# Attention scores as three fp16 products instead of one fp32 product

### Which function is being tuned?

```python
# x: (4, 1024, 256) fp32, ctx: (4, 77, 256) fp32; 16 heads of d_k = 16
x = x + attn0(layernorm(x), ctx, ctx)            # changed
x = x + product_key_experts(layernorm(x))        # 64 x 64 experts, top 8 of 8 heads
x = x + attn1(layernorm(x), ctx, ctx, mask)      # changed; rotary embedding, mask
x = x + routed_experts(layernorm(x))             # 8 experts, top 1

scores = jnp.einsum('bhqd,bhkd->bhqk', Q, K) / jnp.sqrt(jnp.float32(16))
attn = softmax(scores)                           # attn1: masked, Q and K rotated first
out = jnp.einsum('bhqk,bhkd->bhqd', attn, V)
```

### What was edited?

Keys are divided by a unit per partition (the largest absolute key over 8) and split into a high fp16 half and a low one. The query is multiplied by the same unit, rounded to fp16 by ScalarE (`q_hi`), and VectorE computes the rest (`q_lo`) from PSUM. A score group is the sum of three fp16 products, low by high, high by high and high by low, instead of one fp32 product.

```diff
-        keys_bd = sb("keys_bd", [P, DC, B, HU, SK])
+        keys_bd = sb("keys_bd", [P, DC, 2, B, HU, SK], F16)
-        qT = sb("qT", [P, 2, DC, P])
+        q_hi, q_lo = sb("q_hi", [P, 2, DC, P], F16), sb("q_lo", [P, 2, DC, P], F16)
 # TensorE, scores(j, p, k)
                 if k == 0:
-                    pe.wait_ge(q_copied, j + 1)
+                    pe.wait_ge(q_low, j + 1)
...
-                pe.matmul(bank, qT[:, p, k // 2, :], keys_bd[:, k // 2, j // TPB, (k % 2) * GRP:(k % 2 + 1) * GRP, :],
-                          start=(mask is None), stop=True).then_inc(s_ready, 1)
+                for n, (q_part, part) in enumerate(((q_lo, 0), (q_hi, 0), (q_hi, 1))):
+                    last = pe.matmul(bank, q_part[:, p, k // 2, :],
+                                     keys_bd[:, k // 2, part, j // TPB, (k % 2) * GRP:(k % 2 + 1) * GRP, :],
+                                     start=(mask is None and n == 0), stop=(n == 2))
+                last.then_inc(s_ready, 1)
 # TensorE, step, ahead of the query's product
-                        pe.wait_ge(q_copied, i + 2)
+                        pe.wait_ge(q_low, i + 2)
 # ScalarE: setup, and step
+            def spread_keys():
+                act.wait_ge(key_split, DC)
+                for h in range(HU):
+                    act.activation(keys_bd[:, 0, 0, :, h, :], k_hi[:, 0], ACT.Copy, scale=bm[:, h:h + 1]).then_inc(keys_spread, 1)
-                    act.activation(qT[:, c % 2], ps_q[:, 0], ACT.Copy).then_inc(q_copied, 1)
+                    act.activation(q_hi[:, c % 2], ps_q[:, 0], ACT.Copy, scale=k_unit[:, 0:1]).then_inc(q_copied, 1)
 # VectorE
+            def low(j, p):
+                if not inside(j):
+                    return
+                dve.wait_ge(q_copied, j + 1)
+                dve.scalar_tensor_tensor(q_lo[:, p], turned_q if rope else ps_q[:, 0], k_unit[:, 0:1], q_hi[:, p],
+                                         ALU.mult, ALU.subtract).then_inc(q_low, 1)
 # VectorE, setup: per half c of the keys, a product with the block mask for each of 4 batches ...
-                    for b in range(B):
-                        last = dve.tensor_tensor(keys_bd[:, c, b], rk[:, b].unsqueeze(1).broadcast_to([P, HU, SK]),
-                                                 bm[:].unsqueeze(2).broadcast_to([P, HU, SK]), ALU.mult)
 # ... becomes maxima, unit, high and low halves, and 24 copies by head
+                dve.tensor_reduce(k_max[:, c:c + 1], k32[c], AX.X, ALU.max, apply_absolute_value=True).then_inc(key_fit, 1)
...
+                dve.tensor_scalar(k_hi[:, c].rearrange("p b k -> p (b k)"), k32[c], k_fit[:, 0:1], None, ALU.mult).then_inc(key_split, 1)
...
+                dve.scalar_tensor_tensor(k_lo[:, c].rearrange("p b k -> p (b k)"), k32[c], k_fit[:, 0:1],
+                                         k_hi[:, c].rearrange("p b k -> p (b k)"), ALU.mult, ALU.subtract).then_inc(key_split, 1)
...
+            for c, part, src in ((0, 1, k_lo), (1, 0, k_hi), (1, 1, k_lo)):
+                for h in range(HU):
+                    dve.tensor_scalar(keys_bd[:, c, part, :, h, :], src[:, c], bm[:, h:h + 1], None, ALU.mult).then_inc(key_split, 1)
 # VectorE, step
                 less_max(i + 1, (c + 1) % 2, 3)
                 bias(i + 3, t + (c + 3) // 2, (c + 3) % 2)
+                low(i + 2, c % 2)
                 if inside(i):
                     dve.wait_ge(av_ready, i + 1)
```

More of the change, by code:

```diff
@@ L34 @@
 PH, NKEYS, TOPK = 8, 64, 8
+KS = 8.0
 E8, CAP = 8, N // 8
@@ L133, in attention @@
         wq, wo = (sb(n, [P, DC, DR]) for n in ("wq", "wo"))
-        keys_bd = sb("keys_bd", [P, DC, B, HU, SK])
+        keys_bd = sb("keys_bd", [P, DC, 2, B, HU, SK], F16)
+        k_hi, k_lo = sb("k_hi", [P, DC, B, SK], F16), sb("k_lo", [P, DC, B, SK], F16)
+        k_max, k_unit, k_fit = sb("k_max", [P, DC + 1]), sb("k_unit", [P, 1]), sb("k_fit", [P, 1])
         vals = sb("vals", [SK, B, H, DK + 1])
@@ L156, in attention @@
             cos, sin = sb("cos", [P, TPB, DK // 2]), sb("sin", [P, TPB, 2, DK // 2])
-            rk = sb("rk", [P, B, SK])
+            rk = sb("rk", [P, DC, B, SK])
             rt = sb("rt", [P, 2, H, 2, DK // 2])
@@ L184, in attention @@
         proj_ready, proj_used, setup_done = (sem(n) for n in ("proj_ready", "proj_used", "setup_done"))
+        key_fit, key_split, keys_spread, q_low = (sem(n) for n in ("key_fit", "key_split", "keys_spread", "q_low"))
         zeroed, spread, spread_too = sem("zeroed"), sem("spread"), sem("spread_too")
@@ L357, in _ @@
                 pe.wait_ge(setup_done, 1)
+                pe.wait_ge(keys_spread, HU)
             def scores(j, p, k):
@@ L467, in _ @@
                 scale_act(act)
+            def spread_keys():
+                act.wait_ge(key_split, DC)
+                for h in range(HU):
+                    act.activation(keys_bd[:, 0, 0, :, h, :], k_hi[:, 0], ACT.Copy, scale=bm[:, h:h + 1]).then_inc(keys_spread, 1)
+            if not route:
+                spread_keys()
             if fresh:
@@ L498, in step @@
                     act.wait_ge(qT_ready, i + 3)
-                    act.activation(qT[:, c % 2], turned_q, ACT.Copy).then_inc(q_copied, 1)
+                    if isinstance(i, int) and i == -2:
+                        act.wait_ge(key_fit, DC + 3)
+                    act.activation(q_hi[:, c % 2], turned_q, ACT.Copy, scale=k_unit[:, 0:1]).then_inc(q_copied, 1)
                 exps(i + 1, (c + 1) % 2, 1)
@@ L572, in rotate @@
                                   ALU.add).then_inc(rotated, 1)
+            def low(j, p):
[4 more added lines that the diff above has]
+                                         ALU.mult, ALU.subtract).then_inc(q_low, 1)
             n, m = 0, 0
+            k32 = []
             if not fresh:
@@ L592, in _ @@
                     dve.wait_ge(proj_ready, n + 1)
-                    if c:
-                        dve.wait_ge(keys_turned, m)
                     cos_b = cos_k[:].unsqueeze(1).broadcast_to([P, B, SK])
@@ L598, in _ @@
                     k1 = ps_s[:, (n + 1) % 2, 0:B * SK].rearrange("p (b k) -> p b k", b=B)
-                    dve.tensor_tensor(rk[:], k0, cos_b, ALU.mult).then_inc(proj_used, 1)
+                    dve.tensor_tensor(rk[:, c], k0, cos_b, ALU.mult).then_inc(proj_used, 1)
                     dve.wait_ge(proj_ready, n + 2)
@@ L603, in _ @@
                     dve.wait_ge(proj_used, n + 2)
-                    dve.tensor_tensor(rk[:], rk[:], tmp, ALU.add).then_inc(keys_turned, 1)
+                    dve.tensor_tensor(rk[:, c], rk[:, c], tmp, ALU.add).then_inc(keys_turned, 1)
                     m += 1
@@ L607, in _ @@
                     n += 2
+                    k32.append(rk[:, c].rearrange("p b k -> p (b k)"))
                     if route and c == 0:
@@ L610, in _ @@
                         bias(0, 0, 0)
-                    if route and c == 1:
-                        rotate(0, 0)
-                        bias(1, 0, 1)
-                    for b in range(B):
-                        last = dve.tensor_tensor(keys_bd[:, c, b], rk[:, b].unsqueeze(1).broadcast_to([P, HU, SK]),
-                                                 bm[:].unsqueeze(2).broadcast_to([P, HU, SK]), ALU.mult)
-                    last.then_inc(keys_turned, 1)
-                    m += 1
@@ L619, in _ @@
                 else:
                     dve.wait_ge(proj_ready, n + 1)
[L621 to L626, removed]
-                    n += 1
+                    k32.append(ps_s[:, n % 2, 0:B * SK])
@@ new lines, in _ @@
+                    n += 1
+                dve.tensor_reduce(k_max[:, c:c + 1], k32[c], AX.X, ALU.max, apply_absolute_value=True).then_inc(key_fit, 1)
+            dve.wait_ge(key_fit, DC)
+            dve.tensor_reduce(k_max[:, DC:DC + 1], k_max[:, 0:DC], AX.X, ALU.max).then_inc(key_fit, 1)
+            dve.wait_ge(key_fit, DC + 1)
+            dve.tensor_scalar(k_unit[:], k_max[:, DC:DC + 1], 1e-30, 1.0 / KS, ALU.max, ALU.mult).then_inc(key_fit, 1)
+            dve.wait_ge(key_fit, DC + 2)
+            dve.reciprocal(k_fit[:], k_unit[:]).then_inc(key_fit, 1)
@@ new lines, in _ @@
+            dve.wait_ge(key_fit, DC + 3)
+            for c in range(DC):
+                dve.tensor_scalar(k_hi[:, c].rearrange("p b k -> p (b k)"), k32[c], k_fit[:, 0:1], None, ALU.mult).then_inc(key_split, 1)
+            if route:
+                rotate(0, 0)
+            dve.wait_ge(key_split, DC)
+            for c in range(DC):
+                dve.scalar_tensor_tensor(k_lo[:, c].rearrange("p b k -> p (b k)"), k32[c], k_fit[:, 0:1],
+                                         k_hi[:, c].rearrange("p b k -> p (b k)"), ALU.mult, ALU.subtract).then_inc(key_split, 1)
@@ L628, in _ @@
+            if not rope:
+                dve.sem_inc(proj_used, DC)
+            dve.wait_ge(key_split, 2 * DC)
+            for c, part, src in ((0, 1, k_lo), (1, 0, k_hi), (1, 1, k_lo)):
+                for h in range(HU):
```

(5 more changed lines are left out.)

### What did one profiled run look like?

The page is one execution under the profiler, slowest core; times in us unless marked ns, Lnnn a source line. Parts: engine busy times, 40 slices in busy tenths (PEclk is TensorE's granted clock), DMA queues, the critical chain, the costliest instruction groups (busy, mean ns, idle before and its releaser), DMA issues. The chain is left out here.

```text
span 1821.3 us, 45934 instructions
## 1 busy us (share of the span) xinstructions
PE 1678.7 (92%) x17752; PEld 1400.0 (77%) x17752; DVE 1411.9 (78%) x5177; ACT 519.7 (29%) x901; POOL 133.4 (7%) x181
## 2 busy tenths in 40 slices
PE   3999998689999999999999999999978899999568
PEld 2888887468888888888888888888866688787445
DVE  5677775878888888888888888888882888888744
ACT  1444442531231122123112212311201344343212
POOL 2000000000000000000000000000001111132234
PEclk7999997799999999999999999999978999999879
DMA  8211113000110110101010000000001122231131
GB/s 272 67 52 50 47 47 125 18 8 2 30 32 2 31 31 11 23 31 30 4 31 27 3 25 25 26 2 13 14 13 45 43 74 88 67 107 63 58 115 58
DMA packets 67358, 82.37 MB, mean 45 GB/s; under 512 B 16315, under 2 KB 59013, under 8 KB 66646
## 3 DMA queue, kind: packets, MB, share of 16 engines
q1 hardware_dynamic: 55286, 58.53, 11.0%
q0 software_dynamic: 7712, 16.88, 3.1%
q10 hardware_dynamic: 4160, 4.19, 0.7%
HBM read 59.32 MB, written 25.30 MB: 46 GB/s over the span
## 5 line engine op out<-in xcount | busy, mean ns | idle before, releaser
L930 PE MATMUL pe_ps_o<-pe_up,pb_hid 128*128 128x256 f32 x2048 | 450.7, 381 | 1.4 <-DVE pb_hid L1172 1.4
L930 PEld LDWEIGHTS pe_ps_o<-pe_up,pb_hid 128*128 128x128 f32 x2048 | 389.1, 191 | 53.3 <-DVE pb_hid L1172 1.6
L1012 ACT ACTIVATE pb_hid<-pe_ps_h,pe_back 128x512 f32<-128x512 f32 x256 | 175.8, 687 | 417.9 <-PE pe_ps_h L907 417.9
L907 PE MATMUL pe_ps_h<-pe_x_hi,pe_down_hi 128*128 128x256 f16 x1024 | 281.1, 275 | 1.1 <-ACT pb_hid L1012 1.1
L907 PE MATMUL pe_ps_h<-pe_x_lo,pe_down_hi 128*128 128x256 f16 x1024 | 279.9, 273 | 0.0
L907 PE MATMUL pe_ps_h<-pe_x_hi,pe_down_lo 128*128 128x256 f16 x1024 | 279.8, 273 | 0.0
L1172 DVE TENSOR_TENSOR pb_hid<-pb_hid,pe_ps_w 128x512 f32<-128x512 f32 x256 | 164.4, 683 | 100.9 <-PE pe_ps_w L920 100.4
L396 PEld LDWEIGHTS a_ps_v<-a_vals_bd,a_pT 128*128 128x128 f32 x1280 | 186.1, 191 | 31.4 <-issue 2.6
L396 PE MATMUL a_ps_v<-a_vals_bd,a_pT 128*128 128x136 f32 (+1 forms) x1280 | 191.3, 281 | 0.3 <-ACT a_pT L475 0.2
L920 PEld LDWEIGHTS pe_ps_w<-pe_cols,pe_rows 64*128 64x128 f16 x8192 | 132.1, 97 | 68.8 <-issue 68.8
L372 PE MATMUL a_ps_s<-a_keys_bd,a_qT 128*128 128x308 f32 (+1 forms) x512 | 177.5, 429 | 3.0 <-DVE a_pr L550 2.5
(11 more groups left out here) (226 smaller groups left out, 2332.7 us busy)
## 6 DMA issues: line engine op xcount, KB each, us to landing
slots_d<-in_blank SPq DMA_DIRECT2D x8, 520.0 KB, 10.1
a_x_all<-in_x ACTq DMA_DIRECT2D x4, 1024.0 KB, 14.5
a_xa<-in_x POOLq DMA_DIRECT2D x32, 128.0 KB, 2.3
a_xr<-in_x SPq DMA_DIRECT2D x32, 128.0 KB, 2.1
pb_hid<-in_down SPq DMA_DIRECT2D x1, 4096.0 KB, 18.4
x<-a_xo SPq DMA_DIRECT2D x32, 128.0 KB, 1.7
pe_x<-x SPq DMA_DIRECT2D x16, 256.0 KB, 6.9
pe_up<-in_up SPq DMA_DIRECT2D x1, 4096.0 KB, 12.4
```

The lines of the kernel that those rows point to most:

```text
L907: last = pe.matmul(ps_h[:, g % 2, j, :], w_part[:, c, f, :], x_part[:, p, c, :], start=(c == 0 and n == 0), stop=(c == DC - 1 and n == 2))
L930: last = pe.matmul(ps_o[:, q, :], hid[:, p, f, q * P:(q + 1) * P], up[:, f, :], start=(f == 0), stop=(f == NF - 1))
L1012: act.activation(hid[:, p, 2 * g:2 * g + 2, :], ps_h[:, g % 2], ACT.Gelu, scale=back[:, 0:1]).then_inc(hid_ready, 1)
```

### How long did it take before?

| what | value |
|---|---|
| time, median of 3 runs | 1821.79 us (1821.77 to 1823.28) |
| the profiled execution: time, span | 1823.0 us, 1821.3 us |
| TensorE busy | 1678.7 us (92%) |
| VectorE busy | 1411.9 us (78%) |
| ScalarE busy | 519.7 us (29%) |
| score products (fp32), x512 | 177.5 us busy, 429 ns mean |
| row maxima of the scores, x256 | 121.3 us busy, 474 ns mean |
| stretch 135 to 180 us (first attention) | TensorE 45.00 of 45 us, VectorE 32.72, clock 1.00 |
| stretch 1500 to 1545 us (second attention) | TensorE 45.00 of 45 us, VectorE 37.45, clock 1.00 |

### Faster or slower?

New time over old: 1.024, so slower.

The kernel became slower: 1866.32 us median of 4 runs (1864.47 to 1866.80), against 1822.53 us of the kernel before, timed alongside; ratio 1.024, 95% interval 1.0227 to 1.0253.

A forecast was written before the change was run, and what follows sets the result against it. The prediction took TensorE to set the pace in both attentions: 1822 us plus 34 (15 + 19) for the steps plus 5 for setup gave 1861, lowered to 1858 for tiles with routing work; range 1838 to 1872 us.

The forecast's parts named there:

- The gain of the products: In each score group, three two-byte products take about 0.39 us instead of 0.52: 0.13 us less, 0.5 us per tile.
- The in-order wait: TensorE's first group of the next tile waits for VectorE's low half: 0.98 us new delay per tile, first attention 0.47 net.
- The chain up to the start of the low half: From the fourth group's start: scores done at 0.55 us, VectorE's maximum until 1.1, subtraction until about 1.5.
- handover: From the low half's end on VectorE, 1.92 us, to TensorE's first group of the next tile, about 1.96 us.
- The second attention: The mask's bias joins the same chain, about 0.1 us more: 0.6 us net per tile, 19 us over 31 steps.
- The setup of the keys: Ahead of each attention's first scores, maxima, splits and scaled copies replace eight products of 5.71 us: 2 to 4 us more.
- the allowance for tiles in which the routing already holds TensorE up: Some tiles where VectorE's routing work already delays TensorE should lose less: 1858 us said instead of the summed 1861.
- The opposite case: Low half in time, no wait; TensorE keeps 0.5 us in each of 64 tiles, less setup: 1795 us; faster 0.07.

### Why was the prediction right, and where a term was mis-sized?

**The main cause.** TensorE executes in order, and the change puts VectorE's low half of the query (`q_lo`) between the last score group of one tile and the first of the next: the low half stands in VectorE's program behind the last group's maximum and subtraction. TensorE therefore waits about 1.25 us in a step of the first attention and 1.12 us in an ordinary one of the second: 66.4 us over the 56 steps from 60 to 300 and from 1445 to 1720 us. Moving the low half ahead of the last group's maximum, and nothing else, took the kernel from 1866.3 to 1820.6 us, 0.17% below the kernel before. Taking the wait alone out of the first attention (its low product read the high half instead) shortened that attention's step from 8.59 to 7.91 us, against 7.86 before.

That VectorE's instructions go in strict order is also what the Trainium skill states (PSUM — Partial Sum Buffer, section "Engine vs sequencer instructions": the queues of ScalarE, VectorE and GpSimd are "strict FIFO", and matmuls start and complete in program order). The traces agree: moving one line of VectorE's program moved TensorE's first product from 2.27 to 0.86 us behind the last group's start.

**The gain of the products: right.** Three fp16 products were forecast at 0.39 us a group against 0.52 of the fp32 one; the trace after shows 0.39. That is 0.13 us less TensorE work in each of 256 groups, 33 us in all. TensorE's busy time fell by 32 us, but that agreement is partly luck: with the low half moved ahead and the same products it fell by only 22 us (1656.9 against 1678.7), so busy time does not measure the products alone. The Trainium skill says that a true fp32 product takes four passes through the array (FP8 and Floating Point Precision, section "TensorE Precision Notes"); 0.52 us against 0.13 for one fp16 product of the same 308 columns agrees. The prediction called the fp32 product two passes, after its two records, which changed no number in it.

**The in-order wait: right in mechanism, too small in the first attention.** Forecast was that the next tile's first group would begin 1.96 us behind the start of the last group; measured 2.27. The chain up to the start of the low half is right (forecast about 1.5, measured 1.50). The low half itself took 0.47 us instead of the 0.42 of the operation that priced it, and, the larger part, 0.30 us passed from its end to the product, where the forecast had 0.04. That handover is the term that was mis-sized. The first attention is a hardware loop; with its steps written out the handover fell to 0.07 us and the step from 8.59 to 8.36 us, next to the 8.33 us (7.86 + 0.47) of the forecast. What was to come back within the step came: of the 1.29 us by which the next group started later (2.27 against 0.98) the step kept 0.73, and 0.56 returned, where about 0.5 had been forecast for three shorter groups and a wait for the attention output that vanishes. Over the attention the steps cost 20.9 us instead of 15.

**The second attention: right.** Its steps are written out, the handover was 0.07 us, and an ordinary step grew by 0.64 us, forecast 0.6; the steps together cost 17.6 us, forecast 19 less about 3 for the tiles in which VectorE's routing already holds TensorE up.

**The setup of the keys: right.** 2.3 us in each attention, forecast 2 to 4.

**The sum.** 1858 us was forecast and 1866.3 measured. Of the 8 us between them about 6 are the handover and the longer low half in the loop (20.9 us of steps against 15). Another 1.6 are the allowance for tiles in which the routing already holds TensorE up: 17.6 us of steps in the second attention, where 19 less 3 had been reckoned. And by 0.7 us the kernel before itself differed beside these runs (1822.5 against 1821.8), which is within the spread of its runs.

**The opposite case.** The way to a faster kernel that was named, the low half being in time after all at 1795 us, was not the case here. With the low half moved ahead, so that it is in time, the kernel took 1820.6 us and not 1795. In the second attention VectorE idled ahead of the last group's maximum too, 0.97 us before the change, but the low half cannot use most of that time: VectorE first waits 0.80 us for ScalarE's high half, the only idle time that its trace shows in such a step. The low half then delays the maximum, which begins 1.12 us behind the last group's start, where it began 0.73 us behind it with the low half in its first place. The ordinary step stays at 8.6 us, while the last 17 tiles, where VectorE also does most of the routing, take 159.9 instead of 156.4 us. Only the first attention keeps a gain, at about 7.5 us a step instead of 7.86, and there too 0.3 of the hoped 0.5 us: the weight load for the attention output waits 0.33 us for VectorE, where it waited 0.20 before.

### What carries over to other kernels?

When a change gives an engine a new input, find the instruction behind which that input is made, in the program of the engine that makes it, and the one that waits for it first, in the program of the engine that takes it: shorter products were worth 33 us of TensorE's time here (0.13 us in each of 256 groups), and a half-microsecond operation in the wrong place cost 66 us of waiting. Look for the making engine's idle time in the timeline and put the new operation there; ahead of the last maximum VectorE idled 0.69 us in a step of the first attention. Then ask whether the operation's own inputs are there by that time: in the second attention they were not, and the same move only brought the step back to what it had been. A step that got a new wait inside a hardware loop should be priced with the handover of such a wait in that loop, not with one from written-out code.

### What did the runs show that was not expected?

A wait that TensorE runs into inside the hardware loop costs more than its release: 0.30 us from the end of VectorE's operation to the product, against 0.07 us in the same code written out (and 0.07 in the second attention). Before the change TensorE came to this place with its inputs ready, and nothing of it showed. ScalarE's copy of the query, now scaled by a value per partition and written as fp16, took 0.47 us instead of 0.38; it was off the path in the first attention.
